# First batch of the 16-wide heads: operand rows copied inside SBUF, permuted Wq and Wk, rotation on VectorE, clearings split

### What is the reference?

```python
b, s, d = 4, 512, 256; H = 16
x1, x2 = x[..., :128], x[..., 128:]
xr = concatenate([x1 * cos - x2 * sin, x1 * sin + x2 * cos], -1)   # rotation before the projections
q, k, v = xr @ Wq.T + bq, xr @ Wk.T + bk, xr @ Wv.T + bv            # split in 16 heads of 16
att = softmax(q @ k.T / sqrt(16)) @ v
out = layernorm(x + att @ Wo.T + bo)
```

### Which lines change?

- For batch 0, `rows_from_parts` copies q and k from the projections' tiles straight to `rows_q` and `rows_k` by DMA, SBUF to SBUF: 32 transfers of 64 partitions by 2 KB (128 KB) to 16 partitions each, 4 of them issued by ScalarE and 28 by SyncE. The trips of batch 0 through `hop_scratch` (10 writes of 256 KB, 16 reads of 256 KB) are gone. Batches 1 to 3 still go through it, in another layout.
- The columns of Wq, Wk and their biases are permuted on the host, so that 64 neighbouring partitions hold four heads, feature by feature.
- Batch 0's rotation is done by VectorE alone, from two PSUM banks (the two turned halves), with `ST` as room; before, ScalarE copied both halves to `xT` through one bank, and GpSimd did half of the products.
- The clearing of `Vone` was two VectorE memsets of 128x4096; it is now two of 128x2048 on VectorE and two ScalarE activations with scale 0. The memsets of two rows each of `rows_q` and `rows_k` stand ahead of GpSimd's loop.
- The three weights are loaded to three buffers with no waits, and the low parts of Wk and Wv are made after batch 0's rotation. The tables are loaded in another order, `cs` first.
- The norms of the expert stage's output for batches 1 to 3 stood together before step 0. Batch 1's stays before it, those of batches 2 and 3 move to steps 33 to 55, one tile of 128 tokens per step. The placing of batch 0's values moves from before step 0 (its first four groups) to every third step from 3 on.

```diff
-        stage = [turned[:, :, 0:D], part[:, :, 0:D]]
+        stage = [turned[:, :, 0:D], part[:, :, 0:D], xT[:, :, 0:D]]
-        before_heads = Vc[:, 0, :]
+        before_heads = sb("before_heads", [P, NT * 10])
+        NEXT_NORMS = (33, 45)
-        def x_bank(b):
-            return SPARE if b == 0 else ROW_BANK
+        def x_bank(b, c):
+            return MAX_BANKS[c] if b == 0 else ROW_BANK
-            return max(48 + g, (g + 1) * HG * TB + OUT_LAG), max(46 + 2 * g, (g + 1) * HG * TB + OUT_LAG + 1)
+            return STEPS + 3 + 3 * g, max(46 + 2 * g, (g + 1) * HG * TB + OUT_LAG + 1)
...
+            def clear(kt):
+                A.activation(Vone[:, kt].rearrange("p h c -> p (h c)"), bass.AP(ident.tensor, ident.offset, [ident.ap[0], [0, H1], [1, P]]), ACT.Copy, scale=0.0).then_inc(a_own.sem, a_own.inc(("s4 V", kt)))
+
+            clear(0)
             for n, name in enumerate(names):
...
+            clear(1)
...
-                for g in range(DC):
-                    if of_next(s, 33 + 5 * g) == 0:
-                        A.wait_ge(stack_bank(0, 1, g).free, stack_bank(0, 1, g).free_at["stack", 0, 1, g])
-                        hop(A, 0, 1, g)
-                for i in range(QUARTERS):
-                    if of_next(s, 43 + i) == 0:
-                        A.wait_ge(hopped[1][i // 2].sem, hopped[1][i // 2][0, 2])
-                        stack_rows(A, 0, i, 1)
+                if of_next(s, 32) == 0:
+                    rows_from_parts(A, 0, 1)
...
+        def rows_from_parts(engine, i, n):
+
+            hs, g, here = slice(i * HS, (i + 1) * HS), i // 2, slice(i % 2 * P // 2, (i % 2 + 1) * P // 2)
+            engine.wait_ge(stack_bank(0, n, g).free, stack_bank(0, n, g).free_at["stack", 0, n, g])
+            for block, p in enumerate((0, 1, 1, 0) if n else (0, 1, 0, 1)):
+                engine.dma_start(plain((rows_q, rows_k)[n][block * HD:(block + 1) * HD, hs]), plain(stack_out(0, n, p, g)[here])).then_inc(stacked[i].sem, stacked[i].step)
...
+            def clear(kt):
+                V.memset(plain(Vone[:, kt]), 0.0).then_inc(own.sem, own.inc(("s4 V", kt)))
+
             average(0)
+            clear(2)
+            norm(0)
             take_weights(0)
-            norm(0)
-            take_weights(1)
-            take_weights(2)
             V.wait_ge(kit.tables_in.sem, table)
             V.tensor_scalar(bq, bqkv[:, 0, :], HD ** -0.5, None, ALU.mult).then_inc(own.sem, own.inc("s4 bias"))
-            V.memset(plain(Vone[:, 0:TB // 2]), 0.0)
+            V.wait_ge(w_low.sem, w_low["Wq1"])
+            bks = [x_bank(0, c) for c in range(DC)]
+            for c in range(DC):
+                V.wait_ge(bks[0].full, bks[0].full_at["x1", 0, 0])
+                V.wait_ge(bks[1].full, bks[1].full_at["x1", 0, 1])
+                m = V.tensor_tensor(turned[:, c, :], bks[0].ap, cs[:, c, :], ALU.mult)
...
+                m = V.tensor_tensor(ST[c], bks[1].ap, cs[:, 1 - c, :], ALU.mult)
...
+                V.tensor_tensor(turned[:, c, :], turned[:, c, :], ST[c], ALU.add if c else ALU.subtract).then_inc(roped.sem, roped.inc((0, c)))
...
                 if of_next(s, 26) == 0:
-                    V.memset(plain(Vone[:, TB // 2:TB]), 0.0).then_inc(own.sem, own.inc("s4 V"))
+                    take_weights(1)
+                    take_weights(2)
...
-                if of_next(s, 38) == 0:
+                if of_next(s, 46) == 0:
                     average(1)
-                    average(2)
+                    clear(3)
                     norm(1)
-                    average(3)
-                    norm(2)
-                    norm(3)
+                for k in (2, 3):
+                    for t in range(TB):
+                        if s == NEXT_NORMS[k - 2] + t:
+                            average(k, t, t == TB - 1)
+                        if s == NEXT_NORMS[k - 2] + TB + 3 + t:
+                            norm(k, (t,))
...
             for n, name in enumerate(names):
-                if n > 1:
-                    SP.wait_ge(w_low.sem, w_low[names[n - 2]])
-                SP.dma_start(stage[n % 2], T[name]).then_inc(staged[n % 2].sem, staged[n % 2].inc(n // 2))
+                SP.dma_start(stage[n], T[name]).then_inc(staged[n].sem, staged[n].inc("in"))
             norm_loads(SP, (1, 2, 3))
             for s in range(FIRST, LAST):
-                for g in range(DC):
-                    if of_next(s, 33 + 5 * g) == 0:
-                        SP.wait_ge(stack_bank(0, 0, g).free, stack_bank(0, 0, g).free_at["stack", 0, 0, g])
-                        hop(SP, 0, 0, g)
+                for r, i, n in ((33, 0, 0), (34, 1, 0), (35, 1, 1), (38, 2, 0), (39, 2, 1), (40, 3, 0), (41, 3, 1)):
+                    if of_next(s, r) == 0:
+                        rows_from_parts(SP, i, n)
```

More of the change, by code:

```diff
@@ L84, in __init__ @@
         self.acc_d = [nc.dram_tensor("acc_scratch%d" % z, (B * S + CAP, D), f32, kind="Internal").ap() for z in range(2)]
-        self.hop_d = nc.dram_tensor("hop_scratch", (2, 2, H1, 3 * D // H1, S), f32, kind="Internal").ap()
+        self.hop_d = nc.dram_tensor("hop_scratch", (2, 2, 4, 3 * D // H1, H1 // 4, S), f32, kind="Internal").ap()
         self.rinv_d = nc.dram_tensor("rinv_scratch", (2, S), f32, kind="Internal").ap()
@@ L1424, in self_heads @@
         tiles_d = kit.acc_d[0][0:B * S].rearrange("(t p) d -> p t d", p=P)
-        staged = [Signal(kit, "staged1_%d" % z, range(2), step=16) for z in range(2)]
+        staged = [Signal(kit, "staged1_%d" % n, ["in"], step=16) for n in range(3)]
         w_high, w_low = Signal(kit, "w1_high", names), Signal(kit, "w1_low", names)
-        tables = (Wo, T["Wo1"]), (bqkv, T["bqkv"]), (cs, T["cs"]), (bo, bass.AP(T["bo1"].tensor, 0, [[0, P], [1, D]])), (bv, bass.AP(T["bv1"].tensor, 0, [[0, P], [1, D]]))
+        tables = (cs, T["cs"]), (bqkv, T["bqkv"]), (Wo, T["Wo1"]), (bo, bass.AP(T["bo1"].tensor, 0, [[0, P], [1, D]])), (bv, bass.AP(T["bv1"].tensor, 0, [[0, P], [1, D]]))
         kit.tables_in.plan([("s4", n) for n in range(len(tables))])
@@ L1432, in self_heads @@
         v_zeroed = Signal(kit, "s4_v_zeroed", ["V"])
+        a_own = kit.own["act"]
         whole = [u % TB == TB - 1 for u in range(END)]
@@ L1436, in self_heads @@
         weighed = Signal(kit, "s4_weighed")
-        rope_part = Signal(kit, "rope_part", [(b, c) for b in range(B) for c in range(DC)])
+        rope_part = Signal(kit, "rope_part", [(b, c) for b in range(1, B) for c in range(DC)])
         roped = Signal(kit, "roped", [(b, c) for b in range(B) for c in range(DC)])
@@ L1442, in self_heads @@
         HOPS = {0: ((0, 0), (1, 1)), 1: ((0, 0), (1, 1), (0, 2))}
-        hopped = [[Signal(kit, "hopped%d_%d" % (n, g), [(b, k) for b in range(B) for k in range(len(HOPS[n]))], step=16) for g in range(DC)] for n in range(2)]
-        stacked = [Signal(kit, "stacked%d" % i, [(b, n) for b in range(B) for n in range(4)], step=16) for i in range(QUARTERS)]
+        hopped = [[Signal(kit, "hopped%d_%d" % (n, g), [(b, k) for b in range(1, B) for k in range(len(HOPS[n]))], step=16) for g in range(DC)] for n in range(2)]
+        stacked = [Signal(kit, "stacked%d" % i, [(0, n) for n in range(8)] + [(b, n) for b in range(1, B) for n in range(4)], step=16) for i in range(QUARTERS)]
         placed = Signal(kit, "placed", [(b, g) for b in range(B) for g in range(GROUPS)])
@@ L1484, in of_next, with all_stacked @@
             return b + 1 if x == 0 and 0 <= b + 1 < B else None
+        NEXT_NORMS = (33, 45)
         def ahead(s, first, later):
             return 0 if of_next(s, first) == 0 else of_next(s, later) or None
-        def x_bank(b):
-            return SPARE if b == 0 else ROW_BANK
+        def x_bank(b, c):
+            return MAX_BANKS[c] if b == 0 else ROW_BANK
+        def all_stacked(b, i):
+            return stacked[i][b, 3 if b else 7]
         def stack_bank(b, n, g):
@@ L1528, in turn @@
                     PE.wait_ge(normed.sem, normed[b])
-                bk = x_bank(b)
+                bk = x_bank(b, c)
                 PE.wait_ge(bk.free, bk.use(("x1", b, c)))
@@ L1582, in pe @@
                     if j == 0 and h % HS == 0:
-                        PE.wait_ge(stacked[h // HS].sem, stacked[h // HS][b, 3])
+                        PE.wait_ge(stacked[h // HS].sem, all_stacked(b, h // HS))
                     if n:
@@ L1650, in act @@
                 A.dma_start(dst, src).then_inc(kit.tables_in.sem, kit.tables_in.inc(("s4", n)))
+            def clear(kt):
+                A.activation(Vone[:, kt].rearrange("p h c -> p (h c)"), bass.AP(ident.tensor, ident.offset, [ident.ap[0], [0, H1], [1, P]]), ACT.Copy, scale=0.0).then_inc(a_own.sem, a_own.inc(("s4 V", kt)))
+            clear(0)
             for n, name in enumerate(names):
-                A.wait_ge(staged[n % 2].sem, staged[n % 2][n // 2])
-                A.activation(W[name][0], stage[n % 2], ACT.Copy, scale=scale.get(name, 1.0)).then_inc(w_high.sem, w_high.inc(name))
```

(115 more changed lines are left out.)

4 lines of the change are left out of this document (removed).

### Where does the old version spend its time?

The page is one execution under the profiler, slowest core; times in us unless marked ns, Lnnn a source line. Parts: engine busy times, 40 slices in busy tenths (PEclk is TensorE's granted clock), DMA queues, the critical chain, the costliest instruction groups (busy, mean ns, idle before and its releaser), DMA issues.

```text
span 1901.7 us, 23713 instructions
## 1 busy us (share of the span) xinstructions
PE 1651.6 (87%) x7455; PEld 1210.4 (64%) x7455; DVE 1165.3 (61%) x2243; ACT 1010.6 (53%) x1942; POOL 983.1 (52%) x832
## 2 busy tenths in 40 slices
PE   5999985999963999999997999999999999589882
PEld 2677773878852667666665666667767666466651
DVE  5766664666647686978856665675576574642223
ACT  2254443554521577766774776676676675232222
POOL 3100002243325476767882775685585585178885
PEclk9999996999996799999998999999999999689996
DMA  6000004344336323232112111121121021268777
GB/s 221 1 12 21 14 23 152 107 119 132 80 75 168 82 45 101 45 100 45 23 39 78 35 38 27 37 60 26 34 63 27 26 57 29 68 146 187 186 174 177
DMA packets 98225, 146.42 MB, mean 77 GB/s; under 512 B 22871, under 2 KB 63516, under 8 KB 95270
## 3 DMA queue, kind: packets, MB, share of 16 engines
q1 hardware_dynamic: 69472, 106.75, 19.5%
q0 software_dynamic: 18432, 26.36, 7.7%
q10 hardware_dynamic: 10198, 11.80, 2.1%
HBM read 102.09 MB, written 36.41 MB: 73 GB/s over the span
## 4 chain that ended last, share of the span: by engine, by line
PE 35%; POOL 12%; issue 7%; DVE 7%; ACT 5%; DMA 4%; ACTq 0%; SPq 0%; DVEq 0%; POOLq 0%
PE bank L2159 7%; POOL acc_scratch L2978 5%; POOL STp_lo L1913 3%; PE bank L2214 3%; POOL rows L2962 3%; PE bank L2244 3%; PE bank L2258 2%; PE bank L2260 2%; PE bank L2245 2%; PE bank L2259 2%; PE bank L2232 2%; PE bank L1586 2%; PE bank L1523 2%; PE bank L1597 2%; ACT ST_use L2332 2%
## 5 line engine op out<-in xcount | busy, mean ns | idle before, releaser
L2519 POOL TENSOR_TENSOR STp_lo_use<-ST_use,STp_hi_use 128x512 fp32r<-128x512 f32 x256 | 338.0, 1330 | 185.6 <-ACT ST_use L2332 184.7
L1913 POOL TENSOR_TENSOR STp_lo<-ST,STp_hi 128x512 fp32r<-128x512 f32 x192 | 245.1, 1294 | 112.5 <-ACT ST L1671 111.7
L2410 DVE TENSOR_REDUCE nmax_use<-bank 128x1 f32<-128x512 f32 x256 | 173.1, 679 | 99.0 <-PE bank L2232 96.4
L2328 ACT ACTIVATE STp_hi_use<-bank 128x512 fp32r<-128x512 f32 x256 | 153.1, 598 | 148.3 <-PE bank L2260 146.0
L1797 DVE TENSOR_REDUCE nmax<-bank 128x1 f32<-128x512 f32 x256 | 171.5, 684 | 72.3 <-PE bank L1586 71.8
L1586 PE MATMUL bank<-rows_k,rows_q 65*128 65x512 f32 x256 | 132.3, 523 | 39.2 <-DVE nmax L1797 21.7
L1668 ACT ACTIVATE STp_hi<-bank 128x512 fp32r<-128x512 f32 x192 | 116.8, 609 | 77.4 <-PE bank L1597 77.0
L2332 ACT ACTIVATE ST_use<-bank 128x512 f32<-128x512 f32 x256 | 152.5, 596 | 2.4 <-POOL STp_lo_use L2519 2.4
L1671 ACT ACTIVATE ST<-bank 128x512 f32<-128x512 f32 x192 | 118.0, 615 | 0.0
L2978 POOL DMA_INDIRECT acc_scratch<-res,sidx_all x64 | 102.1, 1595 | 24.3 <-issue 18.9
L2244 PE MATMUL bank<-qs,ks 128*128 128x512 f32 x256 | 104.0, 406 | 9.0 <-ACT ST_use L2332 4.7
(11 more groups left out here) (463 smaller groups left out, 4639.0 us busy)
## 6 DMA issues: line engine op xcount, KB each, us to landing
stage<-in_W SPq DMA_DIRECT2D x16, 1024.0 KB, 4.8
Wgu<-in_Wgu SPq DMA_DIRECT2D x32, 384.0 KB, 3.3
rows_q<-hop_scratch SPq DMA_DIRECT2D x32, 256.0 KB, 4.2
ks<-ks SPq DMA_DIRECT2D x64, 128.0 KB, 2.2
rinv<-rinv_scratch SPq DMA_DIRECT2D x64, 128.0 KB, 3.0
rows_k<-hop_scratch SPq DMA_DIRECT2D x24, 256.0 KB, 5.5
hop_scratch<-qkp_hi SPq DMA_DIRECT2D x20, 256.0 KB
X<-acc_scratch SPq DMA_DIRECT2D x8, 512.0 KB, 5.8
```

Source lines behind the costliest of these rows:

```text
L1913: G.tensor_tensor(parts_of(u)[1], ST[u % TB], plain(parts_of(u)[0]), ALU.subtract).then_inc(low.sem, low.inc(u))
L2328: A.activation(STp[u % NHI][0], bk.ap, ACT.Exp)
L2410: V.tensor_reduce(nmax[:, (h % 2) * TB + j:(h % 2) * TB + j + 1], bk.ap, AX.X, ALU.max, negate=True).then_inc(bk.free, 1)
L2519: G.tensor_tensor(STp[u % NHI][1], ST[u % NFULL], plain(STp[u % NHI][0]), ALU.subtract).then_inc(low["pool"].sem, low["pool"].inc(u))
```

### How long did it take before?

| what | value |
|---|---|
| median of three runs | 1902.87 us (1900.31 to 1905.67) |
| the profiled execution's own time | 1903.06 us |
| its span | 1901.7 us |
| PE busy | 1651.6 us (87%) |
| DVE busy | 1165.3 us (61%) |
| ACT busy | 1010.6 us (53%) |
| POOL busy | 983.1 us (52%) |
| granted TensorE clock, mean of the span | 0.942 |
| first and last L1586 matmul (step 0, step 255) | 609.4 and 968.5 us |

### Did it help?

The kernel now needs 5.0% more time.

The changed kernel takes 1997.03 us (median of 4 runs, 1994.61 to 1997.99) against 1904.27 us before: ratio 1.0498, 95% interval 1.0472 to 1.0525. It is 93 us slower.

A forecast was written before the change was run, and what follows sets the result against it. The prediction took the waits before the head stage's first score matmul, finally VectorE's list, as the bound: 1902.9 - 19 + 2 = 1886 us, 8 times in 10 between 1879 and 1894.

The forecast's parts named there:

- The rest shifts unchanged: Kernel after the opening and first steps of the head stage: claimed to shift unchanged, with no further gain or loss.
- The way to a slower kernel that it named: Batch 0's 32 copies queue at some 5 us each, first score about 618 us, 1978 us in all; slower: chance 0.04.
- One landing of about 2.2 us: Batch 0's operand rows: four issues of about 0.7 us and one landing of about 2.2 us replace the HBM trip.
- Step 0 at about 590 us: Head stage opening: first score matmul at 590 us, held by VectorE, 19 us earlier than before.
- VectorE's list: Before the first score: last projection's low part, batch 1's statistics and norm, a quarter clearing (1.7 us), four 1.42 us additions.
- Its step to 584 us: Head stage opening: shorter trip, clearing and rotation alone would bring the first score to about 584 us.
- 15, 3.5 and 5: Savings in us before the first score: HBM trip 15, clearing off the path 3.5, rotation some 5.
- About 2 us given back by placing the values in the first steps: First steps of the head stage: placing the values beside VectorE's maxima costs about 2 us.

### Why was the prediction wrong?

The forecast was 1886 us, faster: the first score matmul of the head stage (step 0) 19 us earlier, 2 us given back in the first steps, and "the rest of the kernel shifts unchanged". The kernel took 1997.03 us, against 1904.27 us before.

- **The rest shifts unchanged: this step failed, and it is the whole of the wrong sign.** From the first to the last of the 256 first-score matmuls the changed kernel takes 464.6 us where the kernel before takes 359.1 us, 105.5 us more, and the opening gives back only 13.5. The cause: batches 1 to 3 still go through the scratch tensor in HBM, and its new layout (four quarters outermost in place of 16 heads) leaves each write of 256 KB with a target of 2 unbroken runs instead of 8. The writes ran at 51 GB/s with a DMA share of 0.12 to 0.13, which fits 2 engines of 16, about 5 us each; SyncE's issues of them took 4.2 and 4.8 us (median) in place of 0.6 us. With the old layout put back and all else of the change kept (the heads of batches 1 to 3 then hold the wrong features, the work is the same), the kernel took 1893.25 us. With the new layout kept and each write cut in two, so that each target is one run, it took 1892.94 us. With the new layout and its permuted columns alone put into the kernel before, it took 2044.63 us. The prediction named no write or read of batches 1 to 3 and took what it did not cost as unchanged.
- **How it becomes time.** Most of it comes from an 8 KB transfer behind the writes in the same queue: PE waited 58.3 us in three pieces for the row of maxima. With that transfer issued by ScalarE, and the writes as slow as before, the kernel took 1931.69 us, 65 us less. Two smaller parts stand in the trace of the changed kernel. PE waits 17.7 us for a PSUM bank that stays full until the tiles which take over its contents have been sent (ScalarE waits 27.7 us for those). And the same 1311 matmuls take 15.0 us longer, at a granted clock of 0.85 over these steps in place of 0.92; in the 14 us in which PE stood still before one of these rows the granted clock was 0.50, and the first matmul after it took 0.80 us, where the median of its kind is 0.40.
- **The way to a slower kernel that it named** was the 32 copies inside SBUF queueing behind one another, 1978 us. The time is near, by luck; the mechanism is not: with all the copies kept, two kernels took 1893 us. The copies did run one behind another, but all 32 within some 30 us (113 to 137 GB/s), about 1 us each and not 5. PE waited once for them, at step 0.
- **One landing of about 2.2 us: mis-sized.** That size came from 128 KB copies elsewhere, mostly issued several us apart; here twelve had been issued when ScalarE issued its last one, and that one landed 9.95 us after its issue. It held step 0 until 595.88 us, but cost little. VectorE was busy with its list until the end of its last addition at 595.16 us, and then stood idle for 1.52 us before the first maximum.
- **Step 0 at about 590 us: measured 595.9 us.** The rotation ended some 6 us late: VectorE's tensor_scalar of 128x2 took 6.98 us, held by a GpSimd memset of 6.92 us which the change had moved to that moment. With the memset made to wait, and the writes in halves, step 0 came at 589.1 us, near the 590 forecast, and the kernel took 1887.26 us. Of the holds, the rotation, the projections and VectorE's list came in the order that the prediction gives; only the last release of step 0 was the copies' and not VectorE's. Its step to 584 us is a slip (609.4 less 15, 3.5 and 5 is 585.9), without effect, as the 590 us of VectorE stood behind it.
- **About 2 us given back by placing the values in the first steps: not told apart.** With the writes in halves the steps took 358.3 us, with the memset later too 363.1 us, against 359.1 us before; the granted clock of these steps differs from kernel to kernel (0.94, 0.93 and 0.92), and PE's busy time in them with it (327.8, 333.8 and 334.0 us), by more than the 2 us.

So without the slow writes the change is worth about 9 us (1901.72 to 1892.94) and not 17. With the memset out of the way as well it is about 12 us (1899.0 to 1887.26); the 3 us between the two are not clear of noise. The layout of the scratch tensor takes 104 us away.

### What carries over to other kernels?

When a change re-lays a scratch tensor, look at the outermost dimension of every DMA that touches it, also in the batches that the change is not about. A target of 2 long runs looks tidier than one of 8 short ones, and here its writes ran at 51 GB/s in place of 160 to 209. Cutting each such write so that its target is one run cost one more issue of 0.6 us per write and returned 104 us here. A small transfer that the critical path waits for should not share an issuing queue with bulk writes, since one blocked issue holds all behind it: moving such a transfer to another queue returned 65 us here.

### What did the runs show of the hardware?

- 256 KB writes to HBM whose target has an outermost dimension of 2 showed a DMA share of 0.12 to 0.13 at 51 GB/s; cut in two, the halves landed in 2.4 us each (median). And when such writes pile up, the issue itself blocks: 5.0 us for an issue that took 0.6 us, even for an 8 KB transfer (4.98 us), which then landed 13.63 us after its issue began in place of 1.8 us.
- The granted clock was 0.50 in the 14 us in which PE stood still, and 0.83 in the 14 us after them; over the steps with three such pauses it was 0.85, against 0.92 in the kernel before, and the same 1311 matmuls took 348.95 us in place of 334.0.
- 128 KB copies from 64 partitions to 16 partitions inside SBUF ran at 113 to 137 GB/s together, with the DMA share at 9 tenths or more, below the 160 to 209 GB/s that the writes to HBM reached at a share of 4 to 5 tenths in the kernel before.
- A GpSimd memset of two partitions held a VectorE tensor_scalar of 128x2 for its whole 6.92 us, though the tensor_scalar began 0.03 us before it by the trace. With the memset behind it the tensor_scalar took 0.17 us, and VectorE's products from PSUM, beside the same memset, 0.69 us. The Trainium skill, page "SBUF — State Buffer", section "Who interferes with whom", says that a VectorE instruction in a two-port mode, which a tensor_scalar can enter, and a GpSimd instruction exclude each other, and that whichever issues first holds the shared ports for its whole length. The same section of the Trainium skill says too that a VectorE instruction with at most one SBUF input, outside the two-port modes, does not contend with GpSimd. The 6.98 us and the 0.69 us agree with the two; which of the tensor_scalar and the memset issued first can't be told from 0.03 us.
